# A pair-product tower on one core: transposes in bundles, swapped copies by DMA, GpSimd folding the whole last stage, quarters copied from SBUF

## The chip, the core and the metric

The kernel runs on one core of a Trainium2 chip, in float32 throughout. The metric is the device time of one execution in microseconds (us), as the median of several. TensorE (PE) multiplies, VectorE (DVE) and ScalarE (ACT) read what it leaves in PSUM, GpSimd (POOL) issues the gathers and adds a little, and SyncE (SP) issues the other transfers.

## What is computed

Thirty-two embedding rows of 64 numbers are looked up for each of 1024 samples. For each of the 496 pairs of fields (i, j) there is a 64x64 matrix, and the pair gives one number for each sample. A small three-layer network follows.

```python
e = jnp.stack([tbl_0[ids[:, 0]], tbl_1[ids[:, 1]], ...], axis=1)      # 1024 x 32 x 64
p, q = e[:, ids_x, :], e[:, ids_y, :]                                 # 496 pairs
z = jnp.einsum('bpj,bpj->bp', jnp.einsum('bpi,pij->bpj', p, w), q)    # 1024 x 496
h = jnp.concatenate([z, dense_ctx], axis=1)                           # 1024 x 512
h = jnp.maximum(h @ W_top1 + b_top1, 0.0)                             # 512
h = jnp.maximum(h @ W_top2 + b_top2, 0.0)                             # 256
y = h @ W_top3
```

## The kernel before

**Stages.** The samples are worked through in five stages, of 128, 128, 256, 256 and 256 samples (`STAGES`). In the code `cols` is that number and `s` the stage. A stage goes over the same 31 steps (`STEPS_OF`, index `k`), each with 256 KB of weights, eight matmuls and 16 pairs.

**Data of a stage.** Two fields are a couple (16 of them), four are a group (8). GpSimd gathers the rows of a couple, two gathers for each 128 samples, all 256 of them one behind the other. TensorE transposes each 128x128 tile into the PSUM bank `tps` (L472). ScalarE copies it to `xs` (L307) and, from the same bank, the four quarter copies that the DVE multiplication needs (`quarters`, L320, four for each couple). The bank is free for the next couple only when all of these are done (`bank_is_free`, L458). Two or three times a stage ScalarE also makes swapped copies out of `xs` (`special`, L337 to L345, four for each group). They are needed in steps 3, 16 and 30, and made at steps 2, 13 and 27.

**A step.** TensorE makes the products of the step into one of three buffers of two banks (`pbuf`, L490). VectorE multiplies them by `quarters`, `special` or `xs` into `prod` (L405, L419) and frees the buffer. That is one buffer a step in the narrow stages (128 samples) and two a step in the wide ones (256); below one such buffer is called a unit. TensorE then sums over the partitions of `prod` with a matrix of ones into `zacc` (L517, the sums): eight matmuls a step. A step can be folded before: one half of its products is added to the other half, by VectorE (L433) or by GpSimd (L296), and the sums take four matmuls. After eight steps ScalarE keeps `zacc` (L350), and VectorE keeps the last block (L438).

**Order.** Every engine has its order written out, and semaphores tie them. Sums come in runs: eight steps at a time, four steps late, in narrow stages; four at a time, three late, in wide ones (`all_sums`). A couple is transposed before the step that `FIRST_AT` or `NEXT_AT` names. Folded are the steps in `FOLDED` by VectorE (0, 0, 6, 9 and 5 of them) and the eight in `POOL_FOLDED`, in the last stage, by GpSimd. The network for the first 512 samples is put between the steps of the fourth stage, in seven pieces (`MLP_AT`, in `tps`); for the other 512 it stands at the end. SP loads the weights of a step eight steps ahead at most, in a ring (L261).

In the profile a float32 matmul of this kernel is two instructions, a transpose is one. So "x16" of L490 is one step, and "x8" of L517 is a folded step's sums.

Of the kernel before, what the change touches and what calls it, by code (L numbers as in the profile page):

```python
# [7 lines left out]
P = 128  # L8
COLS = 512
# [4 lines left out]
PARTNERS = 4  # L14
# [4 lines left out]
H1, H2 = 512, 256  # L19
PS_BUFS = 3  # L20
RING = 28 * COLS
W_RING = 8
ROWS_RING = 24
XS_RING = 24
Q_RING = 3
# [7 lines left out]
FIRST_AT = (0, 0, 0, 0, 1, 1, 3, 4, 6, 7, 9, 11, 14, 16, 19, 22)  # L33
NEXT_AT = (-8, -6, -5, -4, -2, -1, 1, 3, 5, 6, 8, 9, 12, 14, 18, 21)

SWAPPED_AT = {3: 2, 16: 13, 30: 27}

MLP_STAGE, MLP_AT = 3, (7, 11, 15, 16, 19, 20, 22)
DENSE_LOADED_AT, MLP_LOADED_AT = 10, 66

FOLDED = ((), (), (5, 9, 13, 19, 23, 27), (5, 8, 11, 14, 17, 19, 21, 24, 27), (5, 9, 13, 21, 25))

POOL_FOLDED = (12, 14, 17, 18, 20, 22, 24, 26)


def all_steps():
# [12 lines left out]
    for g in range(GROUPS):  # L61
# [10 lines left out]
        if len(plain) >= STEP:  # L72
            steps.append(plain[:STEP])
            plain = plain[STEP:]
# [12 lines left out]
def last_of_group(g):  # L87
    return max(k for k in range(STEPS) if STEPS_OF[k][0][2][:2] == ("fold", g))
# [22 lines left out]
def prod_places():  # L111

    at, found, starts = 0, {}, []
    for s, (_, cols, _, _) in enumerate(STAGES):
# [13 lines left out]
def all_sums():  # L128

    found = {}  # L130
    for s, (_, cols, batch, lag) in enumerate(STAGES):
        for first in range(0, STEPS, batch):
            last = min(first + batch, STEPS) - 1
            at = (s, last + lag)
            if at[1] >= STEPS and s < LAST:
                at = (s + 1, -(-(last + lag - STEPS + 1) * cols // STAGES[s + 1][1]) - 1)
            found.setdefault(at, []).extend((s, k) for k in range(first, last + 1))
    return found


SUMS = all_sums()


def couples_at(s, k):

    return [(t, j) for t in range(len(STAGES)) for j in range(COUPLES)
            if STEPS * t + (NEXT_AT if t else FIRST_AT)[j] == STEPS * s + k]

# [15 lines left out]
def folds_of(s, k):  # L164

    if k not in FOLDED[s]:
        return []
    per_step = STEP // parts(s)
    return [((f + 1) * per_step // 2 - 1, f) for f in range(2)] if per_step > 1 else [(0, None)]


def folds_before(s, k):
    return sum(len(folds_of(t, n)) for t in range(s + 1) for n in range(STEPS if t < s else k))


def build(nc, out, ids, tables, wtiles, wtop1, btop1, wtop2, btop2, wtop3, dense_rows, eye, ones, ones4):
# [4 lines left out]
    with ctx:  # L181
# [10 lines left out]

        xs = sb("xs", [P, XS_RING, COLS])

        quarters = sb("quarters", [P, Q_RING, 2, COLS])
        special = sb("special", [P, SPECIALS, 2, COLS])
# [20 lines left out]

        ids_loaded = sem("ids_loaded")
# [3 lines left out]
        gathered = [[sem(f"gathered{s}_{j}") for j in range(COUPLES)] for s in range(len(STAGES))]  # L222
# [3 lines left out]
        quarters_ready = sem("quarters_ready")  # L226
        special_ready = sem("special_ready")
# [27 lines left out]
        def _(sp):  # L255
            sp.dma_start(idx[:], ids).then_inc(ids_loaded, 16)
            for b in range(len(STAGES) * STEPS):
# [4 lines left out]
                if b == 0:  # L262
                    sp.dma_start(ident[:], eye).then_inc(consts_loaded, 16)
                    sp.dma_start(window[:], ones).then_inc(consts_loaded, 16)
                    sp.dma_start(window4[:], ones4).then_inc(consts_loaded, 16)
                if b == DENSE_LOADED_AT:
                    sp.dma_start(dense[:], dense_rows).then_inc(dense_loaded, 16)
# [32 lines left out]
        def _(act):  # L300
            def copy_couple(s, j):
# [7 lines left out]
                if g == 0:  # L309
                    return  # L310
# [360 lines left out]
```

## Time and profile before

| | us |
|---|---|
| median of three runs | 453.84 (453.69 to 454.53) |
| the profiled execution | 454.33 |
| its span | 452.5 |
| PE busy | 419.7 (93%) |
| VectorE busy | 314.7 (70%) |
| GpSimd busy | 266.4 (59%) |
| ScalarE busy | 191.3 (42%) |

The profiled execution is 1.8 us longer than its span, and 0.5 us over the median. The granted TensorE clock is full in all 40 slices. The first product of the third stage begins at 128.1 us, of the fourth at 222.3 and of the fifth at 337.9; the last product of the fifth ends at 421.7. A reader finds three things in the page: the busy shares, the chain of work that ended last, and the idle time before a group of instructions with what ended it. TensorE has the most work, so idle time counts where it is TensorE's.

### The profile page before, as it was taken

What the parts mean: (1) busy time and instruction counts of PE and PEld (TensorE: products, weight loads), DVE (VectorE), ACT (ScalarE), POOL (GpSimd) and SP (SyncE); (2) the same over time, 40 slices, a digit from 0 to 9 for tenths busy, and PEclk for the clock granted to TensorE, in tenths of its full rate; (3) what the DMA queues carried; (4) which work ended last, traced back from release to release, by engine and by line L of the source; (5) the groups of instructions that cost most, each with busy time, mean ns of one, the idle gap of its engine ahead of it and who ended that gap; (6) DMA issues with size and microseconds to landing.
All of it is one profiled execution on the core that took longest, in us unless ns stands there. A gap on an engine that the chain in (4) does not pass through costs nothing.

```text
span 452.5 us, 11970 instructions
## 1 busy us (share of the span) xinstructions
PE 419.7 (93%) x4968; PEld 295.4 (65%) x4968; DVE 314.7 (70%) x329; ACT 191.3 (42%) x550; POOL 266.4 (59%) x268
## 2 busy tenths in 40 slices
PE   0579899999999999999999999999989999999997
PEld 0468778888777776666665665655657667676442
DVE  0177586776579899877785875747888889899400
ACT  1575356653576353106472362221457337113022
POOL 5777777777777777777777777765730004444000
PEclk9999999999999999999999999999999999999999
DMA  7276565666774444434443433323433233320000
GB/s 225 51 217 185 171 205 172 173 181 181 232 218 121 115 125 120 113 102 106 105 127 75 117 95 75 95 53 87 114 109 94 74 92 95 100 88 1 1 1 0
DMA packets 32010, 52.17 MB, mean 115 GB/s; under 512 B 7379, under 2 KB 7635, under 8 KB 31829
## 3 DMA queue, kind: packets, MB, share of 16 engines
q1 hardware_dynamic: 23764, 43.01, 30.8%
q0 software_dynamic: 8192, 8.40, 10.1%
q8 instruction: 40, 0.66, 0.6%
q14 instruction: 14, 0.11, 0.1%
HBM read 51.38 MB, written 0.00 MB: 114 GB/s over the span
## 4 chain that ended last, share of the span: by engine, by line
PE 79%; ACT 9%; issue 6%; DVE 2%; POOL 2%; DMA 1%; DVEq 0%
PE pbuf L490 42%; PE zacc L517 22%; PE tps L472 5%; ACT quarters L320 4%; PE tps L524 3%; PE pbuf L524 3%; POOL rows L289 2%; DVE prod L405 2%; PE tps L530 2%; PE pbuf L530 2%; PE tps L536 1%; DMA rows<-tbl_d,idx 1%; ACT special L344 1%; ACT special L342 1%; ACT special L345 1%
## 5 line engine op out<-in xcount | busy, mean ns | idle before, releaser
L405 DVE TENSOR_TENSOR prod<-pbuf,quarters 128x1024 f32<-128x1024 f32 x224 | 262.4, 1218 | 97.0 <-PE pbuf L490 94.0
L289 POOL DMA_INDIRECT rows<-tbl_d,idx x256 | 247.4, 966 | 85.5 <-issue 75.6
L490 PE MATMUL pbuf<-xs,weights 64*128 64x256 f32 (+1 forms) x2480 | 251.6, 348 | 2.5 <-DVE prod L405 1.9
L490 PEld LDWEIGHTS pbuf<-xs,weights 64*128 64x128 f32 x2480 | 197.4, 189 | 47.3 <-issue 24.6
L517 PE MATMUL zacc<-prod,window 128*32 128x256 f32 (+1 forms) x2256 | 102.9, 334 | 0.6 <-issue 0.6
L320 ACT ACTIVATE quarters<-tps 32x256 f32<-32x256 f32 (+1 forms) x280 | 92.4, 330 | 3.3
L517 PEld LDWEIGHTS zacc<-prod,window 128*32 128x32 f32 x2256 | 65.5, 110 | 33.9 <-issue 6.3
L307 ACT ACTIVATE xs<-tps 128x256 f32<-128x256 f32 (+1 forms) x80 | 27.3, 341 | 129.1 <-PE tps L472 118.4
L296 POOL TENSOR_TENSOR prod<-prod 128x1024 f32<-128x1024 f32 x8 | 18.9, 2363 | 65.1 <-DVE prod L405 65.1
L472 PE MATMUL tps<-ident,rows 128*128 128x128 f32 x128 | 31.7, 309 | 26.7 <-DMA rows<-tbl_d,idx 15.0
L472 PEld LDWEIGHTS tps<-ident,rows 128*128 128x128 f32 x128 | 14.4, 142 | 47.1 <-issue 44.7
L350 ACT ACTIVATE zs<-zacc 128x256 f32<-128x256 f32 (+1 forms) x15 | 5.1, 341 | 65.8 <-PE zacc L517 65.8
L433 DVE TENSOR_TENSOR prod<-prod 128x512 f32<-128x512 f32 x40 | 27.7, 693 | 0.0
L419 DVE TENSOR_TENSOR prod<-pbuf,special 128x512 f32<-128x512 f32 (+1 forms) x40 | 21.8, 577 | 8.2 <-PE pbuf L490 5.9
L524 PE MATMUL tps<-zs,wt 128*128 128x512 f32 x32 | 14.8, 605 | 0.0
L524 PE MATMUL pbuf<-zs,wt 128*128 128x512 f32 x32 | 14.3, 599 | 0.0
L419 DVE TENSOR_TENSOR prod<-pbuf,xs 128x512 f32<-128x512 f32 (+1 forms) x20 | 11.5, 577 | 1.7 <-PE pbuf L490 1.7
L358 ACT ACTIVATE h1s<-pbuf,b 128x512 f32<-128x512 f32 x4 | 2.7, 687 | 21.3 <-PE pbuf L524 21.3
L358 ACT ACTIVATE h1s<-tps,b 128x512 f32<-128x512 f32 x4 | 2.7, 687 | 19.8 <-PE tps L524 19.8
L524 PEld LDWEIGHTS pbuf<-zs,wt 128*128 128x128 f32 x32 | 5.9, 190 | 7.5 <-issue 7.5
L524 PEld LDWEIGHTS tps<-zs,wt 128*128 128x128 f32 x32 | 5.8, 190 | 7.3 <-issue 7.3
L438 DVE TENSOR_TENSOR zs<-zacc,dense 128x256 f32<-128x256 f32 (+1 forms) x5 | 1.9, 370 | 10.8 <-PE zacc L517 10.8
(22 smaller groups left out, 89.8 us busy)
## 6 DMA issues: line engine op xcount, KB each, us to landing
weights<-wtiles_d SPq DMA_DIRECT2D x155, 256.0 KB, 2.8
rows<-tbl_d,idx POOLq DMA_INDIRECT x256, 2.9
wt<-wtop_d SPq DMA_DIRECT2D x1, 1024.0 KB
dense<-dense_d SPq DMA_DIRECT2D x1, 512.0 KB
wt<-wtop_d SPq DMA_DIRECT2D x1, 512.0 KB
idx<-ids_d SPq DMA_DIRECT2D x1, 128.0 KB, 2.1
ident<-eye_d SPq DMA_DIRECT2D x1, 64.0 KB, 2.3
y_d<-h1s SPq DMA_DIRECT2D x2, 2.0 KB
```

Of the source, the lines that this page charges most:

```text
L289: pool.indirect_dma_start(rows[:, c % ROWS_RING, f * EMBED:(f + 1) * EMBED], None, tables[2 * j + f], bass.IndirectOffsetOnAxis(ap=idx[:, ...
L296: nc.gpsimd.tensor_tensor(both[:, :, 0, :], both[:, :, 0, :], both[:, :, 1, :], ALU.add).then_inc(pool_folded, 1)
L307: nc.scalar.activation(xs[:, x_slot(s, j), 0:cols], tps[:, 0:cols], ACT.Copy).then_inc(x_ready, 1)
L320: done = nc.scalar.activation(to[at:at + PART, part, :], tps[of:of + PART, 0:cols], ACT.Copy)
L405: done = nc.vector.tensor_tensor(to, of, q, ALU.mult)
L419: done = nc.vector.tensor_tensor(to[:, :, h, :], of, q, ALU.mult)
L433: nc.vector.tensor_tensor(to, to, of, ALU.add).then_inc(folded, 1)
L472: done = nc.tensor.transpose(tps[:, c * P:(c + 1) * P], rows[:, (first + c) % ROWS_RING, :], ident[:])
L490: done = nc.tensor.matmul(to[:, n, :], weights[a:a + EMBED, b % W_RING, duo * P:(duo + 1) * P], xs[a:a + EMBED, x_slot(s, i // 2), 0:cols] ...
L517: done = nc.tensor.matmul(zacc[32 * g:32 * (g + 1), 0:cols], ones_at, products_at(s, k, at, 1), start=(n == 0 and part == 0), stop=((n == ...
L524: done = nc.tensor.matmul(bank, wt1[:, kb, m * P:(m + 1) * P], zs[:, kb, h * COLS:(h + 1) * COLS], start=(kb == 0), stop=(kb == BLOCKS - 1))
L530: done = nc.tensor.matmul(bank, wt2[:, kb, m * P:(m + 1) * P], h1s[:, kb, :], start=(kb == 0), stop=(kb == H1 // P - 1))
```

## The change

- `FIRST_AT`/`NEXT_AT` give way to `BUNDLES`: two couples (four, in the second stage) are transposed together, until `tps` is full, and ScalarE takes the bank in one copy of 512 columns. An entry is (step, first couple, couples); a negative step lies in the stage before.
- The quarters come out of `xs` in SBUF, eight copies for each group, up to six steps ahead of their first use. The bank no longer waits for them.
- The swapped copies are DMAs that SP issues, four for each group, between its loads of weights: 12, 12 and 8 of them a stage, at steps 2, 18 and 27, for the steps 6, 22 and 30. ScalarE makes none.
- The sums go by a table, `SUMS_AT`: an entry (after, left) sums, after step `after`, all steps below `left`. The runs are shorter, and lie later.
- `FOLDS_AT` and `POOL_FOLDED`: VectorE folds 9, 3, 7, 17 and 0 steps, each in two instructions of half a step, and GpSimd folds 28 of the 31 steps of the last stage.
- The rings of `prod`, `rows`, `xs` and `quarters` are longer (`xs` and `quarters` narrower), the first 32 columns of the ids are loaded by themselves, the plain steps are now 6, 22 and 30, and `MLP_AT` is moved.

```diff
-STAGES = ((0, 128, 8, 4), (128, 128, 8, 4), (256, 256, 4, 3), (512, 256, 4, 3), (768, 256, 4, 3))
+STAGES = ((0, 128), (128, 128), (256, 256), (512, 256), (768, 256))
...
+BUNDLES = (
+    ((0, 0, 2), (0, 2, 2), (1, 4, 2), (4, 6, 2), (7, 8, 2), (10, 10, 2), (15, 12, 2), (22, 14, 2)),
+    ((-3, 0, 4), (0, 4, 4), (3, 8, 4), (11, 12, 4)),
+    ((-14, 0, 2), (-4, 2, 2), (-2, 4, 2), (0, 6, 2), (4, 8, 2), (7, 10, 2), (12, 12, 2), (19, 14, 2)),
...
+SUMS_AT = (
...
+    ((8, 1), (11, 8), (13, 10), (17, 12), (19, 16), (22, 21), (24, 22), (25, 23), (27, 24), (29, 25), (32, 28),
+     (34, 31)),
+)
+FOLDS_AT = (
+    {1: (0,), 2: (2,), 4: (4,), 7: (7,), 10: (9,), 21: (19,), 25: (24,), 27: (27,), 30: (29,)},
+    {3: (2,), 12: (10,), 14: (13,)},
...
+    {},
+)
...
-FOLDED = ((), (), (5, 9, 13, 19, 23, 27), (5, 8, 11, 14, 17, 19, 21, 24, 27), (5, 9, 13, 21, 25))
-POOL_FOLDED = (12, 14, 17, 18, 20, 22, 24, 26)
+POOL_FOLDED = (
+    0, 1, 2, 3, 4, 5, 7, 8, 9, 10, 11, 12, 13, 14, 15, 16, 17, 18, 19, 20, 21, 23, 24, 25, 26, 27, 28, 29
+)
-SWAPPED_AT = {3: 2, 16: 13, 30: 27}
+SWAPPED_AT = {6: 2, 22: 18, 30: 27}
+QUARTERS_EARLY = 6
-MLP_STAGE, MLP_AT = 3, (7, 11, 15, 16, 19, 20, 22)
+MLP_STAGE, MLP_AT = 3, (5, 7, 11, 18, 20, 21, 29)
...
+            def load_specials(s, k):
+                cols = STAGES[s][1]
+                sp.wait_ge(x_ready, bundles_with(s, 2 * max(specials_of(k)) + 1))
+                before = [n for n in SWAPPED_AT if n < k]
+                if before:
+                    sp.wait_ge(drained, units_before(s, max(before) + 1))
+                elif s:
+                    sp.wait_ge(drained, units_before(s - 1, max(SWAPPED_AT) + 1))
...
+                    for f in range(2):
+                        for to, (of, half) in zip((lower, upper), pieces[f]):
+                            sp.dma_start(special[to, n, f, 0:cols], of[half, :]).then_inc(special_loaded, 16)
...
+            def copy_bundle(b):
...
+                of = tps[:, 0:couples * cols].rearrange("p (n c) -> p n c", c=cols)
+                nc.scalar.activation(xs[:, slot:slot + couples, 0:cols], of, ACT.Copy).then_inc(x_ready, 1)
+            def copy_quarters(s, g):
...
+                for n in range(PARTNERS):
+                    f = n % 2
                     for part in range(2):
                         of = EMBED * f + PART * part
-                        done = nc.scalar.activation(to[at:at + PART, part, :], tps[of:of + PART, 0:cols], ACT.Copy)
-                done.then_inc(quarters_ready, 1)
-            def copy_specials(s, k):
...
+                        done = nc.scalar.activation(quarters[PART * n:PART * (n + 1), number % Q_RING, part, 0:cols],
+                                                    xs[of:of + PART, x_slot(s, 2 * g + n // 2), 0:cols], ACT.Copy)
...
-            def bank_is_free(couples, groups):
-                pe.wait_ge(x_ready, couples)
-                past, j = divmod(couples, COUPLES)
-                pe.wait_ge(quarters_ready, 2 * (GROUPS - 1) * past + max(0, j - 2))
+            def bank_is_free(bundles, groups):
+                pe.wait_ge(x_ready, bundles)
```

**TensorE in the last stage.** In the order lists one matmul is one instruction, so x8 of L490 (L525 after) is a step, and of L517 (L552) an unfolded step's sums. Before, from step 16 of the last stage to its end:

```order
L490 MATMUL pbuf<-xs,weights 128x256 x24
L472 MATMUL tps<-ident,rows 128x128 x2
L490 MATMUL pbuf<-xs,weights 128x256 x8
L517 MATMUL zacc<-prod,window 32x256 x20
L490 MATMUL pbuf<-xs,weights 128x256 x16
L472 MATMUL tps<-ident,rows 128x128 x2
L490 MATMUL pbuf<-xs,weights 128x256 x16
L517 MATMUL zacc<-prod,window 32x256 x24
L490 MATMUL pbuf<-xs,weights 128x256 x32
L517 MATMUL zacc<-prod,window 32x256 x20
L490 MATMUL pbuf<-xs,weights 128x256 x32
L517 MATMUL zacc<-prod,window 32x256 x20
```

After, from step 16 of the last stage to step 27:

```order
L525 MATMUL pbuf<-xs,weights 128x256 x16
L552 MATMUL zacc<-prod,window 32x256 x8
L525 MATMUL pbuf<-xs,weights 128x256 x16
L552 MATMUL zacc<-prod,window 32x256 x16
L525 MATMUL pbuf<-xs,weights 128x256 x24
L552 MATMUL zacc<-prod,window 32x256 x20
L525 MATMUL pbuf<-xs,weights 128x256 x16
L552 MATMUL zacc<-prod,window 32x256 x4
L525 MATMUL pbuf<-xs,weights 128x256 x8
L552 MATMUL zacc<-prod,window 32x256 x8
L525 MATMUL pbuf<-xs,weights 128x256 x16
L552 MATMUL zacc<-prod,window 32x256 x4
```

The runs of three and four steps became runs of one to three, with short sums between.

**ScalarE in the third and fourth stage.** Before, around a set of swapped copies of the third stage (L307 empties the bank, L320 quarters, L342 to L345 and L337 to L340 swapped copies):

```order
L320 ACTIVATE quarters<-tps 32x256 x4
L342 ACTIVATE special<-xs 64x256
L343 ACTIVATE special<-xs 64x256
L344 ACTIVATE special<-xs 64x256
L345 ACTIVATE special<-xs 64x256
L337 ACTIVATE special<-xs 64x256
L338 ACTIVATE special<-xs 64x256
L339 ACTIVATE special<-xs 64x256
L340 ACTIVATE special<-xs 64x256
```

After, in the third stage (L375 empties the bank, L388 quarters, L394 keeps a block of sums):

```order
L375 ACTIVATE xs<-tps 128x512
L388 ACTIVATE quarters<-xs 32x256 x8
L375 ACTIVATE xs<-tps 128x512
L388 ACTIVATE quarters<-xs 32x256 x8
L394 ACTIVATE zs<-zacc 128x256
L375 ACTIVATE xs<-tps 128x512
```

The swapped copies are gone from ScalarE, and the bank is empty after one copy.

**SP.** Before, its transfers up to those of the network:

```order
L261 DMA weights<-wtiles_d 128x512 x10
L267 DMA dense<-dense_d 128x1024
L261 DMA weights<-wtiles_d 128x512 x56
L270 DMA wt<-wtop_d 128x2048
L270 DMA wt<-wtop_d 128x1024
```

After, from the second stage into the third:

```order
L312 DMA special<-xs 64x128 x11
L292 DMA weights<-wtiles_d 128x512 [waits products] x16
L312 DMA special<-xs 64x128 [waits drained,x_ready]
L312 DMA special<-xs 64x128 x11
L292 DMA weights<-wtiles_d 128x512 [waits products] x9
L312 DMA special<-xs 64x128 [waits drained,x_ready]
L312 DMA special<-xs 64x128 x7
L292 DMA weights<-wtiles_d 128x512 [waits products] x6
```

The loads of weights now stand in one queue with the swapped copies, behind the waits for `x_ready` and `drained`.

## Rows read from the trace of the kernel before

**Rows 1.** Waits, longest in total first: us in total, times, longest.
```profile
PE tps L472 <- DMA rows<-tbl_d,idx: 15.0, 4, 9.8
PE tps L472 <- ACT quarters L320: 10.3, 13, 2.0
```

**Rows 2.** Stretches: us, busy us of each engine, clock, DMA share, GB/s.
```profile
128.10:219.10 91.00, 88.39 (x987) 62.14 (x985) 78.37 (x82) 41.51 (x110) 69.33 (x72) 1.00 0.45 119
219.10:335.10 116.00, 113.74 (x1017) 70.82 (x1015) 83.00 (x89) 45.41 (x115) 83.53 (x85) 1.00 0.37 96
335.10:421.70 86.60, 86.09 (x922) 60.11 (x924) 77.72 (x80) 32.75 (x86) 18.85 (x8) 1.00 0.25 74
```

**Rows 3.** The chain that ended last, wide stages: start, us, what.
```profile
219.16 3.16 PE zacc L517 x56
...
224.25 0.37 PE tps L472 x2
224.62 3.65 PE pbuf L490 x32
228.27 2.73 PE zacc L517 x48
...
235.40 1.93 PE pbuf L490 x16
...
258.78 3.63 PE tps L524 x8
```

**Rows 4.** The same chain, first stage (128 samples).
```profile
33.69 1.99 PE pbuf L490 x32
35.68 0.26 PE tps L472
35.94 1.09 PE pbuf L490 x16
37.03 3.67 PE zacc L517 x128
```

**Rows 5.** Gathers on GpSimd, in order of time: start, us.
```profile
17.03 0.94 POOL L289 DMA_INDIRECT rows<-tbl_d,idx  x1 [0.30 <-issue]
...
123.13 0.94 POOL L289 DMA_INDIRECT rows<-tbl_d,idx  x1 [0.30 <-issue]
...
332.34 0.94 POOL L289 DMA_INDIRECT rows<-tbl_d,idx  x1 [0.30 <-issue]
```

**Rows 6.** The chain again: the landing of the twelfth gather.
```profile
17.03 2.86 DMA rows<-tbl_d,idx
```

**Rows 7.** Groups by line and shape: count | busy us, mean ns | idle before.
```profile
L337 ACT ACTIVATE special<-xs 64x256 f32<-64x256 f32 x12 | 5.0, 415 | 0.2
L433 DVE TENSOR_TENSOR prod<-prod 128x512 f32<-128x512 f32 x40 | 27.7, 693 | 0.0
```

**Rows 8.** TensorE in order of time, from the fourth stage's end into the last.
```profile
332.81 0.41 PE L472 MATMUL tps<-ident,rows 128*128 128x128 f32 x2 [1.09 <-ACT quarters L320]
...
403.17 8.12 PE L490 MATMUL pbuf<-xs,weights 64*128 64x256 f32 x64
```

**Rows 9.** VectorE in the last stage, in order of time.
```profile
393.57 6.88 DVE L405 TENSOR_TENSOR prod<-pbuf,quarters 128x1024 f32<-128x1024 f32 x6 [1.20 <-PE pbuf L490]
400.37 0.81 DVE L433 TENSOR_TENSOR prod<-prod 128x512 f32<-128x512 f32 x1
```

**Rows 10.** GpSimd's folds in the same stretch.
```profile
398.27 2.36 POOL L296 TENSOR_TENSOR prod<-prod 128x1024 f32<-128x1024 f32 x1 [3.38 <-DVE prod L405]
```

**Rows 11.** SP's queue at the start, in order of time.
```profile
2.14 0.43 SPq L264 DMA_DIRECT2D window<-window_d  x1
```

**Rows 12.** DMA issues of the page: count, KB each, us to landing.
```profile
weights<-wtiles_d SPq DMA_DIRECT2D x155, 256.0 KB, 2.8
```

**Rows 13.** The chain at the end.
```profile
421.67 2.30 PE zacc L517 x40
423.97 5.35 PE pbuf L524 x12
429.31 2.73 PE zacc L517 x48
```

More of the change, by code:

```diff
@@ L113, in prod_places @@
     at, found, starts = 0, {}, []
-    for s, (_, cols, _, _) in enumerate(STAGES):
+    for s, (_, cols) in enumerate(STAGES):
         size = 2 * STEP * cols
@@ L125, with sums_after, bundles_at, bundles_with @@
 PROD_AT = prod_places()
[L128 to L137, printed above, removed]
-    return found
[L141 to L147, printed above, removed]
+def sums_after(s, k):
+    found = []
+    for t, plan in enumerate(SUMS_AT):
+        done = 0
+        for after, left in plan:
+            if STEPS * t + after == STEPS * s + k:
+                found += [(t, n) for n in range(done, left)]
+            done = left
+    return found
+ALL_BUNDLES = [(STEPS * s + at, s, j, n) for s, of in enumerate(BUNDLES) for at, j, n in of]
+def bundles_at(s, k):
+    return [b for b, (at, _, _, _) in enumerate(ALL_BUNDLES) if at == STEPS * s + k]
+def bundles_with(s, j):
+    return [t == s and first <= j < first + n for _, t, first, n in ALL_BUNDLES].index(True) + 1
+def quarters_at(s, k):
+    return [(t, g) for t in range(len(STAGES)) for g in range(1, GROUPS)
+            if max(ALL_BUNDLES[bundles_with(t, 2 * g) - 1][0],
+                   STEPS * t + steps_of_group(g)[0] - QUARTERS_EARLY) == STEPS * s + k]
 def first_chunk(s, j):
@@ L420, in multiply_unit, with fold @@
                 done.then_inc(drained, 1)
[L422 to L424 removed]
+            def fold(s, k):
+                dve.wait_ge(drained, units_before(s, k + 1))
                 cols = STAGES[s][1]
[L426 to L433 removed]
+                for f in range(2):
+                    both = products_at(s, k, QUAD * f, QUAD).rearrange("p (t h c) -> p t h c", h=2, c=cols)
+                    nc.vector.tensor_tensor(both[:, :, 0, :], both[:, :, 0, :], both[:, :, 1, :], ALU.add
+                                            ).then_inc(folded, 1)
             def keep_last_block(s):
@@ L446, in _ @@
                         multiply_unit(s, k, u)
[L447 to L450 removed]
+                    for n in FOLDS_AT[s].get(k, ()):
+                        fold(s, n)
+                    if (s - 1, STEPS - 1) in sums_after(s, k):
                         keep_last_block(s - 1)
[L452 to L453 removed]
             keep_last_block(LAST)
@@ L574, in _ @@
                 first_layer(h, banks[m], m, range(BLOCKS - 1))
-            for at in SUMS:
-                if at[1] >= STEPS:
-                    for t, n in SUMS[at]:
-                        sum_step(t, n)
+            for after, left in SUMS_AT[LAST]:
+                if after >= STEPS:
+                    for n in range(last, left):
+                        sum_step(LAST, n)
+                last = left
             pe.wait_ge(drained, units - PS_BUFS + 2)
```

215 lines of the change are left out of this document (96 added, 119 removed), and 10 rows, old and new, of tables (BUNDLES, FOLDS_AT, SUMS_AT).

## The prediction, made before the changed kernel ran

> **What bounds the kernel now.** I read the waits first, then the busy time by stretches, then the chain that ended last, and last the engines that hand work to TensorE. In the waits, TensorE's idle time is small: 15.0 us for gathered rows, nearly all before 30 us, and 10.3 us in 13 waits for ScalarE's quarter copies [rows 1]. In the stretches TensorE is busy 88 to 86 us of 91.0 and 86.6 in the third and fifth stage, and 113.7 of 116.0 in the fourth; VectorE has 78, 83 and 78 us of work there [rows 2]. So TensorE's work sets the pace from 128 us on, and VectorE is close behind it. Before that it is the gathers: GpSimd issues them without a pause.
>
> **Prices.** From the chain, in the wide stages [rows 3]: a step of products is 1.93 alone and 3.65 for two, so 1.72 each and 0.20 for entering a run. Sums are 3.16 for 56 instructions and 2.73 for 48: 0.43 for a group of four matmuls and 0.15 for entering. A pair of transposes is 0.37, a piece of the network 3.63 for four matmuls, so 1.8 for the seventh piece, which has two. In the narrow stages [rows 4] a step is 1.09 alone and 1.99 for two (0.90 each, 0.19 to enter), sums 3.67 for 32 groups of 4 instructions, so 0.23 for a group of four matmuls (8 instructions), one transpose 0.26. No row shows four transposes in one: two cost 0.11 more than one, so four are 0.37 + 0.22 = 0.59; the other end is two separate pairs, 0.74. I take 0.59, since the matmul is the same; over 20 bundles the other end adds 3.0.
>
> **Check of the prices.** By the written order, the kernel before has from 128.1 to 421.7 93 steps in 63 runs (160.0 + 12.6), 147 groups of sums in 22 runs (63.2 + 3.3), 14 narrow groups (3.2), 42 pairs of transposes (15.5) and the network's seven pieces (6 x 3.63 + 1.8 = 23.6): 281.4. It took 293.6. So 12.2 us were lost there to waits, the ones for the bank (1.09 at 332.81 [rows 8]) and runs of products that VectorE can't follow: four steps took 8.12 [rows 8] where 4 x 1.72 + 0.20 = 7.1.
>
> **First stretch, up to the third stage.** A gather starts each (123.13 - 17.03) / 85 = 1.248 us [rows 5], and the twelfth is there 2.86 after its start [rows 6]. So the rows of gather N are there at 17.03 + 1.248 (N - 12) + 2.86, about 4.9 + 1.248 N. The change doesn't shorten this queue. In the first stage its bundles come due at 15, 20, 25, 30, 35, 40 and 45 us, before which TensorE can't go on; the first stage gains several us by that. But the second stage's third bundle wants gather 56, at 74.8, its fourth 64, at 84.8, and the bundle ahead of the third stage gather 96, at 124.7. TensorE's own work from 84.8 to there is 20 steps in 6 runs (19.1), 57 groups of sums (13.1), three bundles of four (1.8), and 1.5 of waiting for gather 88 at 114.7: it would be there at 121. So it waits, and the first product of the third stage begins at 124.7 + 0.6 = 125.3, against 128.1. This is the smaller half of what the start seems to promise; the 3.7 us of waiting also cover what VectorE (1.15 a step) lags in the narrow stages. What is gained besides: one step of the second stage is left to sum, not seven (2.7 us, counted below).
>
> **From there to the last product.** 93 steps in 53 runs (160.0 + 10.6), 127 groups of sums in 31 runs (54.6 + 4.7), two narrow groups (0.5), 20 bundles (11.8), the network's pieces (23.6): 265.8. One wait for gather 104, at 134.7, where TensorE is at 133.3: 1.4. Together 267.2, and 392.5 with the start. The folds are in this: unfolded sums take two groups a step and folded ones one, and 19, 3 and 6 more steps are folded in the wide stages, counting only what is summed before the last product.
>
> **Is VectorE in time?** Six multiplications take 6.88 [rows 9]: 1.15 each, 2.30 a wide step, 71.3 a stage. A fold's half is 0.69 [rows 7], so 1.39 a step as its upper price. Third stage: 71.3 + 7 x 1.39 = 81 against TensorE's 87; fourth 71.3 + 17 x 1.39 = 95 against 102; last 71.3 against 78. It stays under, by 6 or 7 us each time, with three units between the two. The short runs of products are what makes that enough: a run of two steps is 3.65 against VectorE's 4.60, and 1.5 steps of buffer hold the difference. Where it is tightest I followed it unit by unit, from step 22 of the fourth stage to step 2 of the last (seven steps with little sum between them), and TensorE came out with under 0.5 us of waiting. I put 3 us for all such places, between nothing and the 12.2 of before: 395.5.
>
> **ScalarE.** 36 bank copies at 0.69 or less and 280 quarter copies from SBUF. No row shows one of 32 partitions; the nearest is the swapped copy, 415 ns for 256 columns [rows 7]. A group is eight, 3.3 us, made ahead; the bank is held for 0.7 us and not for 1.9 and more. So the 10.3 us of waits go (most of them are in the 12.2), and nothing of ScalarE is late next: 23 + 6 us in the longest stage.
>
> **SP.** A transfer holds its queue 0.43 us [rows 11], with the gap 0.46. Twelve swapped copies are 5.5 us, and the landing 2.8 if as for weights [rows 12]: 8.3 us. Queued behind are the weights, loaded seven steps ahead: 12 us in a wide stage, about 7 in a narrow one plus its sums. The copies start five steps ahead of their use: over 11 us in a wide stage, hidden; in a narrow one 5 to 6 us, so VectorE waits some 2 us at step 22 of the second stage. The wait for gathers takes that up. Without that cover it would cost 2 us a set.
>
> **GpSimd.** Its last gather begins at about 321.5 by the pace, at 332.3 at the latest, as before [rows 5], while the last stage begins near 316 (125.3, then 87 and 102 by the prices, and 2 of waiting). A fold is 2.36 [rows 10], TensorE's step in that stage 78 / 31 = 2.5. The first sum that needs many folds (steps 1 to 7, after step 11) comes after 12 steps in 7 runs (22.0), 13 groups in 3 runs (6.0) and four bundles (2.4), at 346.4; seven folds from 324 are done at 340.5. Hidden.
>
> VectorE and GpSimd side by side: six multiplications kept their 1.15 while GpSimd folded at 398.27, and the VectorE fold at 400.37, begun under that one, took 0.81 and not 0.69 [rows 7, 9, 10]. The Trainium skill (SBUF — State Buffer, Who interferes with whom) says that a tensor_tensor with both inputs in SBUF contends with GpSimd's reads; this trace agrees with its 0.81. The last stage after has no VectorE fold, so by that rule the sum is unchanged.
>
> **The end.** From the last product to the span's end it was 452.5 - 421.7 = 30.8. The two runs of sums there (2.30 and 2.73 [rows 13]) become one of seven groups, 3.16; the network stays. GpSimd's last fold is done some 2.5 us after VectorE's last step but one, inside the 5.35 of network work. 28.9.
>
> **The sum.** 395.5 + 28.9 = 424.4 of span, and 1.8 outside it: 426.2 in an execution that was 454.3 before. The median before is 0.5 lower than that execution; I forecast **425.7**.
>
> **Rivals.** (1) **TensorE and VectorE still trip over each other** as before: the 12.2 us are lost again in place of 3, through VectorE's 91 to 93% in each wide stage. 435. For it: the slack is smaller than before. Against: the runs are short. (2) **Late helpers**: gathers that end at 333 as before, so that GpSimd's folds run 3 us late at step 11 and recover only 0.15 a step, or swapped copies that land 3 us later than weights do. Three to five us: 430. (3) **The shared port, slower than before**: if a GpSimd fold kept VectorE from its multiplication for its whole 2.36, the last stage would be VectorE's, 71.3 + 28 x 2.36 = 137 in place of 78: 485. It ends slower than before from 1.2 us of blocking in each fold, since (78 + 28 - 71) / 28 = 1.2. Against it stands the 6.88 for six [rows 9]. The Trainium skill (Perfetto Trace Analysis, Optimizing Scalar/DVE Operations) warns that moving work between GpSimd and VectorE might not help as they share a read port; that would be this rival. (4) **The bundles don't do what they say**: four transposes cost 0.74 and the waits for the bank come back as waits for the 0.7 us copy. 3 + 4 us: 433.
>
> **Chances.** Forecast (421 to 430) 0.66, rival 1 0.14, rival 2 0.09, rival 4 0.06, rival 3 0.02, something unseen 0.03 (half of it slower). Range: from the sum with no loss at all and a tighter end, 421, to rival 1 with its 435 and the spare for late helpers, 437. A measurement of this kernel can tell about 0.2%: faster by more 0.96, within it 0.01, slower 0.03.
>
> **What would show it.** The third stage's first product at 125 with a wait for gathered rows ahead of it; TensorE's waits for ScalarE near zero; the last product near 396; VectorE's multiplication at 1.15 beside folds of 2.36; VectorE waiting for no swapped copy in wide stages. Wrong would make it a VectorE without idle time in a wide stage, a fold of GpSimd over 2.5 us, or a wait for weights behind the swapped copies.

## The result, and the profile after

| | before | after |
|---|---|---|
| median, us | 454.18 (453.69 to 455.28, 4 runs) | 435.55 (433.74 to 439.10, 4 runs) |
| ratio, 95% interval | | 0.9596 (0.953 to 0.9662) |
| the profiled execution | 454.33 | 439.1 |
| its span | 452.5 | 437.3 |
| first product of the third stage | 128.1 | 138.04 (forecast 125.3) |
| from there to the last product's end | 293.6 | 270.2 (forecast 270.2) |
| from there to the span's end | 30.8 | 29.1 (forecast 28.9) |

The kernel is 4.0% faster, and 9.9 us slower than forecast, inside the range. The last three rows are of the profiled executions, and put the whole miss in the first two stages: 12.7 us there, nothing behind. The start, which was to be 3 us shorter, became 10 us longer.

The page after, parts 1 and 2 (the last row is TensorE's granted clock in 40 slices), and three groups of its part 5. They answer to [rows 7, 9, 10]:

```profile
PE 401.8 (92%) x4680; PEld 291.6 (67%) x4680; DVE 326.9 (75%) x361; ACT 139.5 (32%) x346; POOL 313.1 (72%) x288
...
PEclk9996999899998999999999999999999999999999
...
L449 DVE TENSOR_TENSOR prod<-pbuf,quarters 128x1024 f32<-128x1024 f32 x224 | 259.9, 1215 | 80.4 <-PE pbuf L525 55.6
...
L362 POOL TENSOR_TENSOR prod<-prod 128x1024 f32<-128x1024 f32 x28 | 65.5, 2370 | 17.2 <-DVE prod L449 17.1
```

ScalarE has 51.8 us less to do and GpSimd 46.7 more. VectorE's multiplication is at 1.215 a time, where it was 1.218; begun one behind the other they are 1.14 apart (9.14 for eight, in long_runs below), where the price was 1.15. A GpSimd fold is at 2.37, as priced. The clock, full in all slices before, is at six tenths in one slice and falls in two others.

The stretches after, in the columns of [rows 2]: first three parts of the span, then the wide stages one by one, then the three places where the clock fell, 2 us each:

```profile
0.00:138.00 138.00, 106.27 (x1920) 94.86 (x1920) 81.70 (x105) 51.24 (x150) 102.76 (x112) 0.95 0.62 181
138.00:408.20 270.20, 269.44 (x2654) 185.78 (x2652) 242.55 (x252) 83.58 (x189) 207.89 (x176) 1.00 0.48 131
408.20:437.30 29.10, 26.12 (x110) 10.92 (x108) 2.61 (x5) 4.71 (x7) 2.42 (x2) 1.00 0.00 0
...
138.00:226.00 88.00, 87.28 (x934) 62.27 (x934) 80.16 (x84) 32.60 (x75) 66.98 (x70) 1.00 0.58 159
226.00:335.00 109.00, 108.96 (x950) 71.59 (x950) 96.95 (x107) 35.71 (x80) 79.40 (x81) 1.00 0.47 126
335.00:408.20 73.20, 73.20 (x778) 51.91 (x776) 65.44 (x63) 15.26 (x36) 61.51 (x27) 1.00 0.39 106
...
36.00:38.00 2.00, 0.28 (x2) 0.29 (x2) 2.00 (x3) 0.00 (x0) 1.39 (x3) 0.78 1.02 342
38.00:40.00 2.00, 2.00 (x18) 1.69 (x18) 0.56 (x1) 1.51 (x5) 1.70 (x2) 0.50 0.96 351
...
78.00:80.00 2.00, 0.00 (x1) 0.00 (x0) 0.91 (x1) 1.91 (x7) 1.39 (x3) 1.00 0.41 103
80.00:82.00 2.00, 1.65 (x52) 1.68 (x56) 0.00 (x0) 0.20 (x1) 1.70 (x2) 0.87 0.36 81
82.00:84.00 2.00, 2.00 (x34) 1.61 (x27) 0.00 (x0) 0.00 (x0) 1.39 (x3) 0.50 0.32 76
...
132.00:134.00 2.00, 0.58 (x12) 0.61 (x16) 0.00 (x0) 1.23 (x4) 1.39 (x3) 0.67 0.92 299
134.00:136.00 2.00, 2.00 (x48) 2.00 (x42) 0.00 (x0) 0.00 (x0) 1.57 (x2) 0.50 0.51 169
```

In the wide stages TensorE is idle for 0.8 of 270.2 us; before it was idle for 5.4 of 293.6 [rows 2]. In the first 138 us it is idle for 31.7. Each fall of the clock to 0.50, the level of 1.2 GHz, stands right behind a gap in TensorE's work. Added up over slices of half a microsecond, these falls cost 3.4, 1.7 and 1.7 us, all of it ahead of the third stage.

What ended those gaps, from the waits after (us in total, times, longest; against [rows 1]):

```profile
PE tps L507 <- DMA rows<-tbl_d,idx: 13.5, 2, 12.6
PE zacc L552 <- ACT zs L394: 8.2, 7, 3.0
...
PE tps L507 <- issue: 5.6, 2, 3.1
...
PE pbuf L525 <- DVE prod L449: 3.9, 5, 1.7
...
DVE prod L464 <- DMA special<-xs: 2.9, 1, 2.9
```

The 10.3 us for the quarter copies are gone, as they should be. A wait that no row of before had stands in their place: 8.2 us for `zs` of L394, ScalarE's copy that keeps a block of eight summed steps (`zacc`). Here are the gaps on TensorE, in order of time ("issue" says that the profile shows no releaser; the transposes there wait in the code for the bundle's gathered rows, and the last of them, gather 24, was issued at 31.69):

```profile
37.72 0.66 PE L507 MATMUL tps<-ident,rows 128*128 128x128 f32 x2 [2.53 <-issue]
...
80.35 3.04 PE L552 MATMUL zacc<-prod,window 128*32 128x128 f32 x72 [2.35 <-ACT zs L394]
...
133.42 4.11 PE L552 MATMUL zacc<-prod,window 128*32 128x128 f32 x96 [2.99 <-ACT zs L394]
137.46 0.66 PE L507 MATMUL tps<-ident,rows 128*128 128x128 f32 x4
138.04 2.00 PE L525 MATMUL pbuf<-xs,weights 64*128 64x256 f32 x16
```

And here is ScalarE before the second and the third of them:

```profile
74.17 0.60 ACT L375 ACTIVATE xs<-tps 128x512 f32<-128x512 f32 x1 [0.29 <-PE tps L507]
74.80 5.10 ACT L388 ACTIVATE quarters<-xs 32x128 f32<-32x128 f32 x16
79.93 0.28 ACT L394 ACTIVATE zs<-zacc 128x128 f32<-128x128 f32 x1
...
128.95 0.60 ACT L375 ACTIVATE xs<-tps 128x512 f32<-128x512 f32 x1
129.58 3.39 ACT L388 ACTIVATE quarters<-xs 32x256 f32<-32x256 f32 x8
133.00 0.28 ACT L394 ACTIVATE zs<-zacc 128x128 f32<-128x128 f32 x1
```

The copy itself is 0.28. It stands behind 16 quarter copies the first time and behind eight the second. `SUMS_AT` lets one run of sums go over the end of a block of eight steps. In the middle of such a run TensorE needs `zacc` kept and free; ScalarE works in its written order, and the quarters of a group not needed for some steps come first.

The spread of the four runs goes with the clock. Their spans were 437.3, 434.6, 431.9 and 432.9, with mean granted clocks of 0.984, 0.988, 0.996 and 0.992; the product of the two is 430.3, 429.4, 430.2 and 429.4. Since the fallen level is half of the full one and TensorE has the work, span x (1 - clock) is about what the clock cost: 7.0, 5.2, 1.7 and 3.5 us. The mean clocks come in steps of 0.004, which is 1.7 us each. The same gaps don't bring the same falls in every run, as the experiments show.

### The profile page after: what moved, and what is told of

It is laid out like the page before. It is cut to its first block, busy times and chain, and to the rows that moved or that the text cites. A ratio compares the mean times of both kernels' runs of the same rounds, so it can differ in the third digit from the quotient of the medians.

```text
span 437.3 us, 11320 instructions
## 1 busy us (share of the span) xinstructions
PE 401.8 (92%) x4680; PEld 291.6 (67%) x4680; DVE 326.9 (75%) x361; ACT 139.5 (32%) x346; POOL 313.1 (72%) x288
## 4 chain that ended last, share of the span: by engine, by line
PE 86%; ACT 4%; issue 4%; DVE 2%; POOL 2%; DMA 1%; DVEq 0%
PE pbuf L525 51%; PE zacc L552 20%; PE tps L507 4%; PE tps L559 3%; PE pbuf L559 3%; ACT quarters L388 3%; PE tps L565 2%; PE pbuf L565 2%; POOL rows L355 2%; DVE prod L449 1%; PE tps L571 1%; DVE prod L464 1%; DMA rows<-tbl_d,idx 1%; ACT zs L394 0%; DVE prod L473 0%
## 5 line engine op out<-in xcount | busy, mean ns | idle before, releaser
L449 DVE TENSOR_TENSOR prod<-pbuf,quarters 128x1024 f32<-128x1024 f32 x224 | 259.9, 1215 | 80.4 <-PE pbuf L525 55.6
L525 PE MATMUL pbuf<-xs,weights 64*128 64x256 f32 (+1 forms) x2480 | 248.2, 349 | 5.2 <-DVE prod L449 3.9
L525 PEld LDWEIGHTS pbuf<-xs,weights 64*128 64x128 f32 x2480 | 202.4, 193 | 47.8 <-issue 30.5
L388 ACT ACTIVATE quarters<-xs 32x256 f32<-32x256 f32 (+1 forms) x280 | 104.0, 371 | 3.9
L552 PE MATMUL zacc<-prod,window 128*32 128x256 f32 (+1 forms) x1968 | 94.6, 339 | 8.3 <-ACT zs L394 8.2
L552 PEld LDWEIGHTS zacc<-prod,window 128*32 128x32 f32 x1968 | 57.3, 112 | 40.0 <-issue 14.7
L362 POOL TENSOR_TENSOR prod<-prod 128x1024 f32<-128x1024 f32 x28 | 65.5, 2370 | 17.2 <-DVE prod L449 17.1
L375 ACT ACTIVATE xs<-tps 128x512 f32<-128x512 f32 (+1 forms) x36 | 19.8, 551 | 153.0 <-PE tps L507 152.9
L507 PE MATMUL tps<-ident,rows 128*128 128x128 f32 x128 | 22.8, 297 | 19.1 <-DMA rows<-tbl_d,idx 13.5
L473 DVE TENSOR_TENSOR prod<-prod 128x512 f32<-128x512 f32 (+1 forms) x72 | 39.8, 597 | 0.3
L394 ACT ACTIVATE zs<-zacc 128x256 f32<-128x256 f32 (+1 forms) x15 | 5.1, 341 | 77.3 <-PE zacc L552 77.2
L565 PE MATMUL tps<-h1s,wt 128*128 128x512 f32 x16 | 7.4, 605 | 0.0
```

The source lines that it names most:

```text
L362: nc.gpsimd.tensor_tensor(both[:, :, 0, :], both[:, :, 0, :], both[:, :, 1, :], ALU.add).then_inc(pool_folded, 1)
L375: nc.scalar.activation(xs[:, slot:slot + couples, 0:cols], of, ACT.Copy).then_inc(x_ready, 1)
L388: done = nc.scalar.activation(quarters[PART * n:PART * (n + 1), number % Q_RING, part, 0:cols], xs[of:of + PART, x_slot(s, 2 * g + n // 2) ...
L449: done = nc.vector.tensor_tensor(to, of, q, ALU.mult)
L473: nc.vector.tensor_tensor(both[:, :, 0, :], both[:, :, 0, :], both[:, :, 1, :], ALU.add).then_inc(folded, 1)
L507: done = nc.tensor.transpose(tps[:, c * P:(c + 1) * P], rows[:, (start + c) % ROWS_RING, :], ident[:])
```

## The experiments

Theory **keeps**: the miss is the copy of `zacc` queued behind quarter copies. Rival **transfers**: SP's swapped copies and the weights behind them make the gathers land late. Rival **ScalarE is better off elsewhere**: the DMA copies themselves are no gain. And for the right half: is it the short runs, the folds or the bundles that gave the 270.2? The changed kernel had medians of 435.55 in the result and 435.26 in after_again. The kernel before ran beside every experiment, and the ratios are to it; "start" is the first product of the third stage and "wide" the time from there to the last product's end, both in the profiled run. The kernel before had medians of 454.1 to 454.7 there.

| | median, us | ratio to before (95%) | start | wide | mean clock |
|---|---|---|---|---|---|
| after_again | 435.26 | 0.959 (0.9548 to 0.9632) | 134.69 | 270.2 | 0.988 |
| quarters_later | 430.85 | 0.9484 (0.9455 to 0.9514) | 127.31 | 272.0 | 0.996 |
| no_swapped | 433.94 | 0.9553 (0.9519 to 0.9588) | 132.46 | 270.2 | 0.992 |
| copies_spread | 435.69 | 0.9585 (0.9558 to 0.9612) | 134.63 | 270.2 | 0.988 |
| act_swapped | 439.63 | 0.9689 (0.9663 to 0.9716) | 138.47 | 270.2 | 0.984 |
| pool_eight | 444.08 | 0.9776 (0.9745 to 0.9807) | 133.42 | 277.1 | 0.996 |
| long_runs | 451.93 | 0.9938 (0.9914 to 0.9962) | 133.19 | 286.0 | 0.992 |
| folds_nine | 439.42 | 0.967 (0.9635 to 0.9706) | 132.35 | 273.6 | 0.996 |
| singles | 442.15 | 0.9741 (0.9699 to 0.9784) | 134.32 | 276.6 | 0.996 |
| block_ends | 430.22 | 0.9469 (0.9442 to 0.9495) | 128.44 | 271.5 | 0.992 |
| ends_spread | 431.19 | 0.9476 (0.9436 to 0.9517) | 126.99 | 273.9 | 0.992 |
| ends_no_swapped | 427.14 | 0.9399 (0.9365 to 0.9433) | 125.17 | 270.9 | 0.996 |

**after_again** is the changed kernel once more.

> The changed kernel itself once more, beside the other runs: 434 to 439 us, the longer ones with the lower mean clock.

It gave the same wide stretch of 270.2 and a start 3.4 us earlier, 1.8 of it by span x (1 - clock): 5.2 in place of 7.0. The wait of 2.53 for gathered rows was 1.32 here, and the two for the keep were 2.35 and 2.98. The clock fell behind both keeps again. Its first fall stood elsewhere, at 30.5, behind a wait of 2.01 for VectorE.

**quarters_later**: the quarters of two groups go behind the block's copy in ScalarE's order.

```diff
+QUARTERS_AFTER = {(1, 3): 33, (2, 2): 62}
...
-            if max(ALL_BUNDLES[bundles_with(t, 2 * g) - 1][0],
+            if max(ALL_BUNDLES[bundles_with(t, 2 * g) - 1][0], QUARTERS_AFTER.get((t, g), 0),
```

> Two sets of quarter copies are made later: group 3 of the second stage at its step 2, and group 2 of the third stage at its step 0, so that ScalarE keeps the block of sums first. Theory A (the late block: TensorE stood 2.35 us at 80.35 and 2.99 us at 133.42 for ScalarE's copy of zacc, which was queued behind 16 and 8 quarter copies, and its granted clock fell to 0.5 for 3.4 us behind each, 1.7 us each): both waits shrink to about 0.5, the clock stays full there, and the time falls by about 4 + 3.4 = 7 us against the changed kernel, to 428. Rival B (the gathers set the third stage's start anyway): the waits move to the gathered rows, the time falls by under 2 us.

4.4 to 4.7 us under the changed kernel, for a later place of 16 of ScalarE's 280 quarter copies. TensorE in order of time at the two places, in the profiled run:

```profile
75.58 2.17 PE L553 MATMUL zacc<-prod,window 128*32 128x128 f32 x72 [0.73 <-ACT zs L395]
...
123.97 2.83 PE L553 MATMUL zacc<-prod,window 128*32 128x128 f32 x96 [0.53 <-ACT zs L395]
126.72 0.66 PE L508 MATMUL tps<-ident,rows 128*128 128x128 f32 x4
127.31 2.00 PE L526 MATMUL pbuf<-xs,weights 64*128 64x256 f32 x16
```

The waits went from 2.35 and 2.99 to 0.73 and 0.53. The same 96 instructions of sums took 2.83 where they had taken 4.11: the second and third falls of the clock are gone too. So the keeps are shown: 4.1 us less of waits, 4.4 to 4.7 in the time. The wide stretch is 1.8 longer, with a wait of 1.1 us for a bundle of transposes in it that the changed kernel didn't have.

How much of the gain is the clock can't be read from this run alone, since a gap doesn't bring a fall each time. In folds_nine below, whose first two stages are those of the changed kernel, the clock was full behind both waits for the keep:

```profile
129.00 2.83 PE L551 MATMUL zacc<-prod,window 128*32 128x128 f32 x96 [2.99 <-ACT zs L393]
```

Its third stage began at 132.35, with one fall of the clock (1.7 us) ahead of it. quarters_later, with one such fall as well, began at 127.31: 5.0 us earlier at the same loss by the clock.

**no_swapped**: SP's swapped copies left out. The tile `special` is filled with ones, VectorE waits for no copy, and those products are other numbers.

```diff
-                        if at == k:
-                            load_specials(s, plain)
+                        pass
```

> All 160 swapped copies are left out (the tile holds ones, so those products are other numbers); SP only loads weights. Theory C (a set of swapped copies holds SP's queue for 7.5 us, the weights then come in a burst of nine at 340 GB/s, and the gathers in flight land some 3 us late, at 37.7 in place of 34.9): the fourth bundle's wait in the first stage goes, with the clock's fall behind it (3.4 us), and VectorE's 2.9 us at 117; 4 to 8 us less than the changed kernel, all before the third stage. Rival: the copies are hidden in the narrow stages too, within 1 us. In the wide stages both expect no difference.

The bundle that started at 37.72 behind a wait, the sixth of the first stage and not the fourth, starts at 36.00 without one. With the copies as in the change, the wait there was 0.70 to 2.67 us in eight traces. The median is 1.3 to 1.6 lower, which the ratios' intervals can't tell apart. The two waits for the keep stand as before, 2.34 and 2.98. If the transfers delay something, the keeps hide most of it.

**copies_spread**: the same copies, one group a step instead of three groups in one step.

```diff
-                        if at == k:
-                            load_specials(s, plain)
+                        if at <= k < at + len(specials_of(plain)):
+                            load_specials(s, plain, k - at)
```

> The groups of a set of swapped copies are issued in following steps, four transfers in each, and not 12 or 8 in one. Theory C (the burst behind a set delays the gathers): part of what leaving them out gains, 2 to 4 us, and the wait near 35 to 38 us shrinks. Rival: the amount of data matters and not its order, within 1 us; or the last group of a set now lands late for step 30 of a narrow stage, up to 2 us slower.

The early gap was 0.19, and the time stayed (435.69). Behind the early gap the keeps are still the later bound.

**act_swapped**: the swapped copies made by ScalarE at the same steps, after its quarters.

```diff
+                        for to, (of, half) in zip((lower, upper), pieces[f]):
+                            done = nc.scalar.activation(special[to, n, f, 0:cols], of[half, :], ACT.Copy)
```

> The one part undone: the swapped copies are ScalarE's again (12, 12 and 8 of them a stage, after the quarters of the same step), all else as changed. Theory: a set of 12 is 3.7 us of ScalarE in a narrow stage and 5.0 in a wide one, in front of bank copies and of the copy of zacc; TensorE waits for them as before the change. 5 to 12 us slower than the changed kernel, most of it as waits of transposes and sums for ScalarE, and some clock lost behind them. Rival: ScalarE has room (busy 32%), within 2 us.

4.1 to 4.4 us over the changed kernel, with a wide stretch of 270.2, the same. ScalarE has 199.1 us of work instead of 139.5, and the wide stages don't notice. All of the loss is in the start, at two places. At 31.7 TensorE waits 3.86 for VectorE where it waited 2.01 in after_again: VectorE waits for quarters that stand behind twelve swapped copies (3.83 us) on ScalarE. And the last wait for the keep is 5.55, since eight swapped copies (2.54 us) joined the queue ahead of it.

```profile
133.20 4.75 PE L574 MATMUL zacc<-prod,window 128*32 128x128 f32 x96 [5.55 <-ACT zs L414]
```

Here too a good part is the clock: span x clock is 430.2 to 430.9 in its four runs, hardly more than the changed kernel's.

**pool_eight**: GpSimd folds eight steps of the last stage, not 28.

```diff
+POOL_FOLDED = (12, 14, 17, 18, 20, 23, 24, 26)
```

> GpSimd folds 8 steps of the last stage and not 28; the other 20 are summed unfolded. If TensorE's work sets the last stage: 20 more groups of sums at 0.43, 8.6 us slower than the changed kernel, all of it in the last stage and the end. Rival (VectorE sets the last stage, and TensorE has room): under 3 us slower. Rival (GpSimd's folds slow VectorE down): less than 8.6 and multiplications above 1.15 us each in the changed kernel only.

8.5 to 8.8 us more, 6.9 of it in the wide stretch and 1.7 at the end, against 20 x 0.43 = 8.6: the price of a group of sums holds. With 20 fewer folds beside it VectorE's multiplication had the same mean:

```profile
L447 DVE TENSOR_TENSOR prod<-pbuf,quarters 128x1024 f32<-128x1024 f32 x224 | 259.9, 1215 | 82.0 <-PE pbuf L523 53.8 <-ACT quarters L386 24.9 <-issue 2.9
...
L360 POOL TENSOR_TENSOR prod<-prod 128x1024 f32<-128x1024 f32 x8 | 18.9, 2369 | 58.7 <-DVE prod L447 58.7
```

Neither engine slows the other here, so rival 3 of the prediction is out.

**long_runs**: sums of the wide stages in runs of four steps, the length that they had before the change.

```diff
+    ((6, 4), (10, 8), (14, 12), (18, 16), (22, 20), (26, 24), (30, 28), (33, 31)),
```

> In the three wide stages the sums go four steps at a time, three steps late, as before the change; folds, bundles and all else as changed. Theory (short runs of products are what lets VectorE, at 91 to 93% of a stage, keep up): TensorE waits for VectorE in runs of four steps; a run of four steps costs about 1 us more than its work, some 20 of them, less 1.5 us for fewer entries: 5 to 12 us slower than the changed kernel. Rival (the length of a run does not matter, only the total): within 2 us, or faster.

16.4 to 16.7 us more, 15.8 of it in the wide stretch (286.0 against 270.2). This is most of what the whole change gives. TensorE and VectorE in order of time in the third stage:

```profile
153.21 8.12 PE L523 MATMUL pbuf<-xs,weights 64*128 64x256 f32 x64
...
176.74 7.08 PE L523 MATMUL pbuf<-xs,weights 64*128 64x256 f32 x56
186.14 2.07 PE L523 MATMUL pbuf<-xs,weights 64*128 64x256 f32 x8 [2.31 <-DVE prod L447]
```

```profile
154.39 9.14 DVE L447 TENSOR_TENSOR prod<-pbuf,quarters 128x1024 f32<-128x1024 f32 x8 [2.52 <-PE pbuf L523]
166.03 2.36 DVE L447 TENSOR_TENSOR prod<-pbuf,quarters 128x1024 f32<-128x1024 f32 x2 [2.50 <-PE pbuf L523]
```

A run of sums of 3.7 us lets VectorE run dry for 2.5; then TensorE makes four steps in 8.12 us, bound by VectorE's 9.14 for their eight units. In the stretch TensorE waits 7.7 us for VectorE where it had no such wait, and its busy time rises from 269.4 to 277.1: the second half of the loss stands inside the runs, where no wait names it, 1.7 us of it the clock, at half behind the gap of 2.31.

**folds_nine**: VectorE folds 9 steps of the fourth stage, not 17.

```diff
+    {1: (0,), 4: (2,), 7: (7,), 10: (9,), 14: (14,), 18: (17,), 21: (20,), 25: (23,), 28: (28,)},
```

> VectorE folds 9 steps of the fourth stage and not 17. If TensorE sets the fourth stage: 8 groups of sums at 0.43, 3.4 us slower than the changed kernel, and VectorE has 11 us more of idle time. Rival (VectorE at 97 of 109 us there is already in the way): no difference, or faster by up to 3 us.

The wide stretch is longer by 3.4 us, 8 x 0.43 to the tenth; the medians are 3.9 to 4.2 apart. Eight folds of 1.39 taken off VectorE bought TensorE nothing.

**singles**: couples transposed one by one in the wide stages.

```diff
+BUNDLES = BUNDLES[:2] + tuple(tuple(e for at, j, n in of for e in ((at - 1, j, 1), (at, j + 1, 1))) for of in BUNDLES[2:])
```

> The bundles of the three wide stages undone: each couple is transposed by itself, the first of two one step earlier, the second where the bundle stood; the bank is emptied in one copy of a couple. By the prices of the rows: two pairs (0.74) for one bundle (0.59) and one more entry into products (0.20), 0.35 for each of 24: 8 us slower than the changed kernel, if nothing else changes. Rival (a bundle's gain is the wait for the bank, which is short either way now): the same 0.35, and no waits of transposes for ScalarE. Rival (the prices overstate it): under 3 us.

6.6 to 6.9 us more, 6.4 of it in the wide stretch. Over the 20 bundles of that stretch this is 0.32 each. Three waits for the bank came back, 3.2 us together, 1.85 of it in one ahead of the stretch.

**block_ends**: quarters_later, and in the first two stages no run of sums goes over a block's end (in the third, an entry (9, 8) does the same for its first block).

```diff
-    ((20, 14), (25, 20), (32, 30), (38, 31)),
-    ((12, 9), (23, 22), (30, 30), (31, 31)),
+    ((19, 8), (20, 14), (24, 16), (25, 20), (31, 24), (32, 30), (38, 31)),
+    ((11, 8), (12, 9), (22, 16), (23, 22), (29, 24), (30, 30), (31, 31)),
```

> The quarter copies moved as in quarters_later, and the runs of sums in the narrow stages (and one in the third) cut where a block of eight steps ends, with a step of products between, so that ScalarE's copy of zacc lies beside products. Theory: the six waits of 0.5 to 0.7 us (3.3 in all) go, and 7 more entries of 0.2 come: about 2 us less than quarters_later, 428 to 429. Rival (the gathers set the start of the third stage): no difference.

No wait for a keep is left, and 430.22 is the fastest time of a kernel that does all of the work: 5.3% under before. Against quarters_later it is 0.6 us lower, which the ratios' intervals can't tell apart. What bounds its start now, TensorE in order of time:

```profile
122.07 2.83 PE L553 MATMUL zacc<-prod,window 128*32 128x128 f32 x96
...
127.43 1.09 PE L508 MATMUL tps<-ident,rows 128*128 128x128 f32 x4 [2.53 <-issue]
128.44 2.08 PE L526 MATMUL pbuf<-xs,weights 64*128 64x256 f32 x8
```

TensorE is ready at 124.9 and gets the rows at 127.4. The pace of the gathers gave 124.7. Behind the gap the four transposes are at 1.09 where they are 0.66 elsewhere: the clock again.

**ends_spread**: block_ends with copies_spread, and the dense inputs loaded at step 25 rather than 10.

```diff
+DENSE_LOADED_AT, MLP_LOADED_AT = 25, 66
```

> block_ends with the swapped copies issued four in a step over following steps, and the dense rows loaded at step 25 in place of 10. In block_ends the third stage began at 128.4, behind a wait for the last gather that was over only at 127.4, where the pace of the gathers says 124.4. If SP's bursts delay the gathers: the wait ends near 125, and 2 to 3 us less than block_ends, 428. Rival: no difference.

The start is 1.4 us earlier and the wide stretch 2.4 longer; the time is the same within the intervals (1 us higher by the medians). Most of the 2.4 can be read: a bundle of transposes of the third stage waited 1.95 us at 149.31, where the longest such wait of block_ends in the stretch was 0.6, and the clock was at half from 149 to 153, which cost 1.7, where block_ends lost 1.1 in the stretch.

**ends_no_swapped**: block_ends with no_swapped, so it too leaves the swapped copies out.

> block_ends with all swapped copies left out (the tile holds ones, so those products are other numbers). If the transfers of SP delay the gathers: the third stage begins at 125.0 to 125.5, 3 us earlier than in block_ends, and the time is 427. Rival (the gathers are late by themselves): 430, as block_ends.

```profile
124.62 0.63 PE L508 MATMUL tps<-ident,rows 128*128 128x128 f32 x4 [1.15 <-issue]
125.17 1.14 PE L526 MATMUL pbuf<-xs,weights 64*128 64x256 f32 x8
```

With both causes gone the transposes start at 124.62 and the first product at 125.17: the forecast's 124.7 and 125.3. GpSimd issued the last gather that they need, the 96th, at the same time in both, in block_ends and here:

```profile
122.15 0.94 POOL L356 DMA_INDIRECT rows<-tbl_d,idx  x1 [0.30 <-issue]
```

```profile
121.98 0.94 POOL L356 DMA_INDIRECT rows<-tbl_d,idx  x1 [0.30 <-issue]
```

So with SP's copies the transposes start 5.3 us behind the issue and without them 2.6: it is the landing that is late. The weights that come bunched behind the copies may do it as well as the copies themselves; no run separates the two.

## Why the prediction was off, step by step

**Right.** The wide stages, the end and the prices. The wide stretch took 270.2 as forecast, and 8.6 and 3.4 us for 20 and 8 groups of sums were met by pool_eight and folds_nine. A bundle of four transposes is 0.58 from start to start (137.46 to 138.04), as I took it. VectorE's multiplication and GpSimd's fold kept 1.215 and 2.37 side by side. VectorE waited for no swapped copy in a wide stage, and 2.94 us for one at step 22 of the second stage, where I had 2:

```profile
106.05 8.00 DVE L449 TENSOR_TENSOR prod<-pbuf,quarters 128x1024 f32<-128x1024 f32 x7
117.00 0.42 DVE L464 TENSOR_TENSOR prod<-pbuf,special 128x256 f32<-128x256 f32 x1 [2.94 <-DMA special<-xs]
```

**Right in sum, wrong in parts.** Of the 270.2 I had 265.8 as TensorE's work and 4.4 as waits. It was 269.4 of busy time, and 0.8 idle; that the sums meet to the tenth is luck. The excess stands inside the runs of products. From start to start 25 of 32 runs of two steps took 3.65 or 3.66, the price; the other seven took 3.69 to 3.96. Two runs of three took 5.79 where the prices give 5.36, and the one of four, over the end of a stage, 8.05 where they give 7.1.

**Wrong: "nothing of ScalarE is late next".** I looked at how much ScalarE has to do, 29 us in its longest stage, and at what it releases to TensorE by the bank. I didn't look at the keep, though L394 is in the order lists that I show. `SUMS_AT` puts it into the middle of a run, and up to 16 quarter copies stand ahead of it in the queue. It was 5.3 us of waits at two places; 4.1 us less of them was worth 4.4 to 4.7 in the time, with the clock (quarters_later).

**Wrong: "the wait for gathers takes that up", of SP's copies.** I priced them by what they hold back in SP's queue and in VectorE. They, or the loads bunched behind them, also delay the landing of the gathers, the very thing whose pace I had made the bound of the stretch. A swapped copy holds SP's queue for a median of 0.60 and up to 1.73 us, not 0.43 [rows 11], as its issues show, first in order of time at the start, then all of them (ns min/median/max):

```profile
20.97 7.55 SPq L312 DMA_DIRECT2D special<-xs  x12
28.56 7.00 SPq L292 DMA_DIRECT2D weights<-wtiles_d  x9
```

```profile
L312 SPq DMA_DIRECT2D special<-xs x160: 462/597/1731, 21.0 to 396.4; - x160
```

The nine loads of weights follow within 7 us, and the DMA share is 1.02 at 342 GB/s when TensorE waits at 37.7. ends_no_swapped against block_ends puts the price at 3.1 us (427.14 against 430.22), of which up to 1.7 is the fall of the clock that the profile of block_ends has from 127 to 131, around the wait that ends at 127.4. The Trainium skill (DMA: Bandwidth & Descriptors, Issuing engines are not separate DMA queues) says that transfers run on the same 16 DMA engines whichever engine started them. The 124.62 without the copies and the 127.43 with them agree.

**Wrong: no term for the clock.** It was full before, so I kept it full. In the profiled run of the changed kernel it was at half behind each of three gaps of 2.35 to 2.99 us, and it cost between 1.7 and 7.0 us a run. The Trainium skill (TensorE: Matmul & The Clock Gate, HAM oscillation — how this bites in real kernels) tells of a kernel in which waits for data bring the clock down each time, so that a wait costs itself and a slow stretch behind it. The trace agrees in part: 96 instructions of sums took 4.11 behind a gap of 2.99, but 2.83 behind the same gap in folds_nine. No run changed the clock alone. Five kernels have the same first two stages, though, and their third stage began at 138.04, 134.69, 133.42, 133.19 and 132.35 (after, after_again, pool_eight, long_runs, folds_nine) with 6.8, 5.1, 1.7, 1.7 and 1.7 us lost to the clock ahead of it. Without that loss all five are at 129.6 to 131.7.

**The rivals.** Rival 1 forecast 435, which is the time that came, but what it names didn't happen: TensorE's waits in the wide stages are 0.6 us. long_runs shows that it would have, with runs of four: 15.8 us. So I gave the short runs less than they are worth. That the time lies in the range is luck in part: its upper end, 437, stood for losses in the wide stages and for late helpers of the last one, and the loss came in the first two stages. Rival 2 had late transfers, in the wrong place: the folds of GpSimd came in time and the gathers of the first stages didn't. Rivals 3 and 4 are out by pool_eight, and by the bundles' 0.58 and the wait for the bank that is gone.

How the 12.7 us at the start divide: 6.8 to 7.0 are the clock, and 5.7 to 5.9 the late keeps and gathers together (4.3 to 6.4 by the five starts above against the forecast's 125.3). The two overlap in the slack of 3.7 us that I had for TensorE there, so the second part can't be split further from this run; between kernels, the keeps are 4.4 to 4.7 and the copies 3.1, each with the clock that goes with it.

## What to carry to other kernels

When work is cut into finer pieces, follow the run across every border it now crosses, and ask of each helper what stands in its queue ahead of the one small instruction that the bound engine will need; total load says nothing about that. Two 0.28 us copies, behind 5.1 and 3.4 us of copies that nobody was waiting for, were worth 4.4 to 4.7 us, and moving the others behind them took two table entries. And where two engines run close to each other over a few buffers, alternate them in pieces no longer than the buffers last: runs of four steps instead of mostly one to three cost 15.8 us of 270. That the buffers set the length is argued; no run changed their number.

## What the runs showed of the hardware

- A gap of 2.3 to 3 us in TensorE's work, in a kernel that is otherwise dense, had a granted clock of 0.50 for 3.4 to 6.8 us behind it at three places of the changed kernel's profiled run, at a cost of half that time. It does not come each time: behind the same gaps of 2.35 and 2.99 the clock stayed full in folds_nine, and behind one of 3.06 at 19.86 in the changed kernel. Span x clock is within 0.9 us in the four runs of the result, which differ by 5 us in time, and within 2.4 in those of after_again.
- SP's queue was held 462 to 1731 ns by a transfer of 32 or 64 KB inside SBUF (median 597), against 0.43 us for a small load at the start.
- Twenty-eight folds on GpSimd beside multiplications that read PSUM left VectorE at 1215 ns, the same as eight of them did.
